# Preparation of the packed edge lists moved into layer 0 and into layer 1's first steps

## What was changed

The prefix sums of the degrees and the flag are computed within layer 0's last steps (two products on TensorE, the arithmetic on VectorE), and the row means of four weights and biases go from layer 0's last steps to its steps 5 and 6. A square root of one column at layer 0's last step loads that function's table. `prepare` keeps clearing the semaphores, and takes the roots and reciprocals that the branch took. The digits, the one-hots, the small products and their evictions go into layer 1's steps -1 to 3, a quarter of the graphs at a time; the DMA of the row ends, their scan and their transposes follow later (steps 6, 7, 6 and 7; before 1, 3, 4 and 6).

```diff
@@ -131,6 +131,11 @@
...
@@ -164,6 +169,10 @@
             @block.gpsimd
             def _(pool):
                 q = Steps(pool, seq_p)
+                pool.memset(below[:, :], 1.0).then_inc(below_ok, 1)
+                pool.wait_ge(below_ok, 1)
+                pool.affine_select(out=below[:, :], in_=below[:, :], compare_op=ALU.is_gt, fill=0.0,
+                                   base=0, pattern=[[1, P]], channel_multiplier=-1).then_inc(below_ok, 1)
...
@@ -262,6 +271,13 @@
...
+                    if n == NG - 3:
+                        pe.wait_ge(below_ok, 2)
+                        pe.wait_ge(flat_ok, 6)
+                        pe.wait_ge(deg_ok, NG)
+                        pe.wait_ge(xT_ok, NG)
+                        pe.matmul(bX[:, 0:B], below[:, :], e.deg[:, :], start=True, stop=True)
+                        pe.matmul(bX[:, P:P + B], e.ones[:, :], e.deg[:, :], start=True, stop=True).then_inc(sum_mm, 1)
                     if n == TURN:
                         pe.wait_ge(late_in, NL)
                         pe.wait_ge(hw_ok, 1)
@@ -305,6 +321,8 @@
                         if l >= 2:
                             act.wait_ge(sum_ok, l - 1)
                         act.activation(sq[:, l % 2, :, :], cur[:, G * l:G * l + G, :], ACT.Square).then_inc(sq_ok, 1)
+                    if n == NG - 1:
+                        act.activation(e.rstd[:, 0:1], e.eps[:, 0:1], ACT.Sqrt).then_inc(root_ok, 1)
                     if n == TURN + 1:
                         act.wait_ge(turn_mm, 1)
                         act.copy(e.Wlr[:, :], bW[:, 0:2 * P + HEADS]).then_inc(turn_ok, 1)
@@ -333,6 +351,22 @@
                             m = v.scalar_tensor_tensor(pr[:, p % 2, g, :], ex[:, p % 2, g, :], rden[:, g:g + 1],
                                                        ain[:, p % 4, g, :], ALU.mult, ALU.add)
                         m.then_inc(pr_ok, 1)
+                    if n == NG - 2:
+                        v.wait_ge(sum_mm, 1)
+                        v.wait_ge(od_mm, NG)
+                        s.add(v.tensor_copy(e.first[:, :], bX[:, 0:B]))
+                        s.add(v.tensor_scalar(e.unmid[:, :], e.deg[:, :], -0.5, -0.5, ALU.mult, ALU.add))
+                        s.add(v.tensor_scalar(e.half[:, :], e.deg[:, :], 0.5, -0.25, ALU.mult, ALU.add))
+                        s.add(v.tensor_reduce(worst[:, 0:1], bX[:, P:P + B], AX.X, ALU.max))
+                        s.add(v.tensor_reduce(worst[:, 1:2], bD[:, :], AX.X, ALU.max))
+                        s.wait()
+                        s.add(v.tensor_scalar(worst[:, 0:1], worst[:, 0:1], float(ECAP), None, ALU.is_gt))
+                        s.add(v.tensor_scalar(worst[:, 1:2], worst[:, 1:2], 0.0, None, ALU.is_gt))
+                        s.add(v.tensor_tensor(e.close[:, :], e.first[:, :], e.deg[:, :], ALU.add))
+                        s.wait()
+                        s.add(v.tensor_tensor(e.unmid[:, :], e.unmid[:, :], e.first[:, :], ALU.subtract))
+                        s.add(v.tensor_tensor(e.general[:, :], worst[:, 0:1], worst[:, 1:2], ALU.max))
+                        s.wait()
                     if has(h):
                         v.wait_ge(s_mm, h + 1)
                         if h >= 2:
@@ -354,10 +388,10 @@
                     if has(l):
                         v.wait_ge(sq_ok, l + 1)
                         v.tensor_reduce(e.sqsum[:, G * l:G * l + G], sq[:, l % 2, :, :], AX.X, ALU.add).then_inc(sum_ok, 1)
-                    if n == NG - 3:
+                    if n == 5:
                         flat(0, e.W2c[:, :], 0, e.W2c[:, :]).then_inc(mean_ok, 1)
                         flat(1, b2r[:, :], 1, e.b2c[:, :]).then_inc(rows_ok, 1)
-                    if n == NG - 2:
+                    if n == 6:
                         flat(2, e.W3[:, :], 2, e.W3[:, :]).then_inc(mean_ok, 1)
                         flat(3, bir[:, :], 3, bic[:, :]).then_inc(rows_ok, 1)
 
@@ -367,70 +401,23 @@
 
     c = ExitStack()
     with c:
...
+        root_ok, rstd_ok = (c.enter_context(nc.semaphore("p_" + k)) for k in ("root_ok", "rstd_ok"))
         with nc.Block() as block:
             @block.gpsimd
             def _(pool):
...
                 for spent in e.spent:
                     pool.sem_clear(spent)
 
...
+            @block.scalar
+            def _(act):
+                act.activation(e.rstd[:, :], e.sqsum[:, :], ACT.Sqrt, bias=e.eps[:, 0:1],
+                               scale=1.0 / P).then_inc(root_ok, 1)
 
             @block.vector
             def _(v):
...
+                v.wait_ge(root_ok, 1)
+                v.reciprocal(e.rstd[:, :], e.rstd[:, :]).then_inc(rstd_ok, 1)
+                v.wait_ge(rstd_ok, 1)
 
 
 class Packed:
...
+        hots = s.SIT[:, 0:2, :, :].rearrange("p t j i -> p (t j i)").bitcast(BF16)
+        digits = s.SIT[:, 2, 0, :].rearrange("p (k g) -> p k g", g=B)
+        parts = s.SIT[:, 2, 2:4, :].rearrange("p j i -> p (j i)").bitcast(I32)[:, 0:3 * B].rearrange("p (k g) -> p k g", g=B)
...
@@ -691,6 +685,11 @@
 
             return m // R + 1
 
+        def hot(n, k):
+            size = B // 4 * (TALL, LOW)[k]
+            base = B // 4 * (TALL + LOW) * n + k * B // 4 * TALL
+            return hots[:, base:base + size].rearrange("p (g d) -> p g d", d=(TALL, LOW)[k])
+
         def pair_bank(pos, k):
             return bU[(pos + k) % 2]
 
@@ -703,12 +702,12 @@
                         if inner or n >= 2:
                             sp.wait_ge(s.c_ok, n - 1)
                         sp.dma_start(s.ain[:, pos % 2, :], e.adj_v[:, n, :]).then_inc(s.a_in[pos % 2], 16)
-                    if n == 1:
-                        sp.wait_ge(spots_ok, 2)
+                    if n == 6:
+                        sp.wait_ge(spots_ok, 4)
                         for k in range(2):
                             sp.dma_start(e.mark_v[HALF_B * k:HALF_B * (k + 1), :].rearrange("g (a b) -> a g b", b=LOW),
                                          spots[:, k, :, :]).then_inc(spots_out, 16)
-                    if n == 3:
+                    if n == 7:
                         sp.wait_ge(spots_out, 32)
                         sp.dma_start(es[:, :], e.mark_v).then_inc(ends_in, 16)
                     if pos == 1 and 1 <= K <= B // R:
@@ -836,7 +835,13 @@
                         gather(0)
                     if A:
                         gather(1)
-                    if n == 6:
+                    if 0 <= n < 4:
+                        pe.wait_ge(hot_ok, 2 * n + 2)
+                        for q in range(B // 4):
+                            d = pe.matmul(ring[0][0:TALL, LOW * q:LOW * (q + 1)], hot(n, 0)[:, q, :], hot(n, 1)[:, q, :],
+                                          start=True, stop=True)
+                        d.then_inc(spot_mm, 1)
+                    if n == 7:
                         pe.wait_ge(rows_ok, 1)
                         transpose_exponentials(ring[2], 0).then_inc(rows_mm, 1)
                         transpose_exponentials(ring[0], 1).then_inc(rows_mm, 1)
@@ -879,8 +884,10 @@
                         pe.wait_ge(s.si_ok, g + 1)
                         if T:
                             pe.wait_ge(at_ok, 2 * K)
-                        if n == 6:
+                        if n == 7:
                             pe.wait_ge(unrow_ok, 2)
+                        if 0 <= n < 4:
+                            pe.wait_ge(spots_ok, n + 1)
                         for k in range(CHUNKS):
                             if S:
                                 pe.wait_ge(w_ok, 3 * m + (k + 1) % 3 + 1)
@@ -909,9 +916,6 @@
             def _(act):
                 normalise_x(act, e, s, 0, 0)
                 start_rows(act, e, s, 0, 0, False)
-                for k in range(2):
-                    act.activation(spots[:, k, :, :], e.wide[2 * k * LOW:2 * k * LOW + ECAP // LOW, 0:HALF_B * LOW].rearrange(
-                        "a (g b) -> a g b", b=LOW), ACT.Copy, scale=-MARK).then_inc(spots_ok, 1)
 
                 def step(K, pos, inner):
                     n = 8 * K + pos
@@ -949,6 +953,11 @@
                         slope(0)
                     if A:
                         slope(1)
+                    if 0 <= n < 4:
+                        act.wait_ge(spot_mm, n + 1)
+                        act.activation(spots[:, n // 2, B // 4 * (n % 2):B // 4 * (n % 2 + 1), :],
+                                       ring[0][0:TALL, :].rearrange("a (g b) -> a g b", b=LOW), ACT.Copy,
+                                       scale=-MARK).then_inc(spots_ok, 1)
                     if soft(n, 6):
                         keep_exponentials(ring[2], 0)
                         keep_exponentials(ring[0], 1)
@@ -1055,11 +1064,11 @@
                     if A:
                         bend(0)
                         bend(1)
-                    if n == 4:
+                    if n == 6:
                         v.wait_ge(ends_in, 16)
```

(33 more changed lines are left out.)

## The computation

```python
x = _layernorm(x + _L0_gnn_ref(x, adj, Wq, Wk, Wv), axis=-1)          # softmax attention, masked by adj, plus adj
x = _layernorm(x + _L1_gnn_ref(x, adj, W_l, W_r, w_attn), axis=-1)    # 8 heads, a score for each edge, softmax over a row's edges
x = _layernorm(x + _L2_gnn_ref(x, adj, W1, b1, W2, b2, gamma, beta))  # a small network for each edge, summed by adj
x = _layernorm(x + _L3_gnn_ref(x, adj, weight, bias), axis=-1)        # normalised adjacency times x @ weight + bias
```

## The kernel as it stood

| what | us |
|---|---|
| time, median of 3 runs (1375.52 to 1377.14) | 1376.66 |
| the profiled execution's own time / its span | 1376.63 / 1374.9 |
| busy in the span: PE, DVE, ACT, POOL | 1239.2, 1122.7, 993.1, 481.5 |
| two pairs of row means on DVE (the helper `flat`) | 101.99 to 103.48, 111.08 to 112.57 |
| PE busy in 115 to 125 us, granted clock | 1.11 of 10, 0.57 |
| PE busy in 125 to 135 us, granted clock | 2.21 of 10, 0.50 |
| PE busy in 135 to 145 us, granted clock | 4.09 of 10, 0.50 |
| PE busy in 145 to 165 us, granted clock | 16.80 of 20, 0.95 |

### Its profile

One profiled execution on the slowest core, in us unless ns is written; L12 is line 12 of the kernel. 1 busy time (PEld: TensorE's weight loads), 2 busy tenths in 40 slices (PEclk: granted clock), 3 DMA queues, 4 the chain that ended last, 5 costly groups with the idle time before them and its releaser, 6 DMA issues. The chain is left out here.

```text
span 1374.9 us, 28236 instructions
## 1 busy us (share of the span) xinstructions
PE 1239.2 (90%) x9211; PEld 1075.1 (78%) x9270; DVE 1122.7 (82%) x2234; ACT 993.1 (72%) x2412; POOL 481.5 (35%) x772
## 2 busy tenths in 40 slices
PE   7992777899999999999998877999999999999777
PEld 6882555788888888888887775888888888888677
DVE  5874688798898979898896765889989898989867
ACT  5771554777777777777776656888888888888745
POOL 2002334565565655556564420000001000011086
PEclk9995899999999999999999998999999999999979
DMA  5310655788888888888887767888778888778144
GB/s 140 93 40 3 214 188 199 265 303 306 291 302 293 303 300 291 307 291 305 291 299 273 254 220 312 318 271 279 274 267 272 275 279 277 262 268 284 41 123 123
DMA packets 132058, 333.20 MB, mean 242 GB/s; under 512 B 14980, under 2 KB 73988, under 8 KB 131908
## 3 DMA queue, kind: packets, MB, share of 16 engines
q1 hardware_dynamic: 131908, 331.33, 69.8%
HBM read 194.64 MB, written 136.64 MB: 241 GB/s over the span
## 5 line engine op out<-in xcount | busy, mean ns | idle before, releaser
L1227 POOL TENSOR_SCALAR c_bb<-bet,deg 128x128 f32<-128x128 f32 x64 | 50.5, 806 | 412.7 <-DVE c_res L1446 412.7
L902 PE MATMUL bank<-b_wt,b_SIT 128*128 128x136 f32 x1280 | 164.6, 284 | 16.6 <-DVE b_wt L1076 12.5
L1256 PE MATMUL wide<-W2c,c_h 128*128 128x128 f32 x1280 | 173.9, 275 | 2.9
L902 PEld LDWEIGHTS bank<-b_wt,b_SIT 128*128 128x128 f32 x1280 | 154.0, 191 | 24.1 <-DVE b_wt L1076 15.0
L1256 PEld LDWEIGHTS wide<-W2c,c_h 128*128 128x128 f32 x1280 | 170.1, 193 | 3.3
L1013 DVE SCALAR_TENSOR_TENSOR b_rl<-duo,b_rh 128x512 fp32r<-128x512 f32 (+1 forms) x192 | 113.1, 594 | 64.2 <-ACT b_rh L927 60.8
L775 POOL TENSOR_TENSOR b_gap<-number,b_unrow 128x1280 bf16<-128x1280 f32 x64 | 150.3, 2349 | 37.8 <-ACT b_far L965 37.8
L927 ACT ACTIVATE b_rh<-duo 128x512 fp32r<-128x512 f32 (+1 forms) x192 | 100.4, 526 | 83.7 <-PE duo L532 83.7
L1386 DVE TENSOR_REDUCE c_var<-c_ysq 128x4 f32<-128x512 f32 (+1 forms) x192 | 113.4, 591 | 42.6 <-ACT c_ysq L1315 42.4
L784 POOL CAST b_put_b<-b_hi 128x8 fp32r<-128x8 f32 x64 | 47.2, 737 | 251.4 <-ACT b_grs L981 132.0
L1076 DVE TENSOR_TENSOR b_wt<-bank,b_aT 128x512 f32<-128x512 f32 (+1 forms) x192 | 103.1, 592 | 30.3 <-PE bank L863 30.3
(11 more groups left out here) (247 smaller groups left out, 3333.7 us busy)
## 6 DMA issues: line engine op xcount, KB each, us to landing
si_d<-b_SI SPq DMA_DIRECT2D x64, 640.0 KB, 3.5
sj_d<-b_SJ SPq DMA_DIRECT2D x64, 640.0 KB, 4.8
b_SJl<-sj_d SPq DMA_DIRECT2D x64, 640.0 KB, 5.2
sit_d<-b_SIT SPq DMA_DIRECT2D x64, 640.0 KB, 6.0
c_SJ<-sj_d SPq DMA_DIRECT2D x64, 640.0 KB, 5.4
c_SI<-si_d SPq DMA_DIRECT2D x64, 640.0 KB, 6.7
c_SIT<-sit_d SPq DMA_DIRECT2D x64, 640.0 KB, 4.3
gr_d<-b_grp SPq DMA_DIRECT2D x64, 96.0 KB, 2.7
```

The costliest lines, as they stand in the source:

```text
L902: d = pe.matmul(ring[1][:, 0:W], s.SIT[:, m % 3, j, :], wt[:, mb, j, :], start=(j == 0), stop=(j == TILES - 1))
L1256: d = pe.matmul(bY[k][:, a:a + P], h[:, k, a:a + P], e.W2c[:, :], start=False, stop=(j == last))
```

## On the chip

Run time went down by 0.83%.

The kernel after takes 1365.39 us in the median of 4 runs (1364.11 to 1367.61), the kernel before 1376.56 (1375.52 to 1377.14) beside it. The ratio is 0.9917, with a 95% interval of 0.9905 to 0.9929: 11.2 us faster, where the forecast time of 1361 meant 15.7. The profiled run of after took 1366.56 us, with a span of 1364.8 us, 10.1 us less than the span before.

A forecast was written before the change was run, and what follows sets the result against it. The prediction took the stretch between layer 0's last sums and layer 1's first scaling as a serial chain behind barriers. It summed 1376.7 - 18.4 + 2.3 = 1360.6 us and predicted 1361, between 1357.5 and 1366.

The forecast's parts named there:

- serial chain behind barriers: Between layer 0's last sums and layer 1's first scaling: work leaving it leaves the end; layer 1 begins 18.4 us earlier.
- The row means: Layer 0's middle: two pairs of 1.5 us moved to earlier steps may push TensorE; 1.5 us allowed together.
- Layer 0's tail: Layer 0's end: without the row means the sums end near 112 us, 113.2 with the means' cost, instead of 115.5.
- The way from the last sum to layer 1: Last sums to layer 1's beginning: barrier 0.5 us, root and reciprocal about 1.0, block end to block start 3.6.
- The roots and the table load: Before layer 1: the table load, begun at 133.83 us, leaves the stretch; root and reciprocal still take about 1.0 us.
- Layer 1's early steps: Layer 1's 7.2 us steps: one-hot quarters of 1.28 us spill about 0.7 us over in three steps; 2.3 us added.
- the small products and their evictions hide: Layer 1's early steps: the products and ScalarE's quarter evictions hide.
- The wait of some 5 us in each of four steps: Layer 1's early steps: one-hots serialise VectorE, TensorE and ScalarE, giving 1379 us; chance of ending slower 0.02.

## Afterwards

### Why the prediction was right in its direction and 4 us too far

The forecast was 1361 us, 15.7 us less than before; the kernel after takes 1365.39 us, 11.2 us less. That is 0.6 us inside the upper end of the range, and two of the four runs lie above it.

**The main cause of the gain.** The forecast said that the stretch between layer 0's last sum and layer 1's beginning is a serial chain behind barriers, and that work taken out of it leaves the end. That was right. The seam, the stretch from the last sum of squares to layer 1's first product for the numbering of edges, shrank from 24.77 to 9.01 us, by 15.8 us, more than the whole gain of 11.2. Put back one at a time, the one-hots and small products lengthen it by 6.6 us, the roots with their table load by 3.3, the row means in layer 0's last steps, behind which GpSimd's pieces of a bias end late, by 2.65, and the prefix sums with the flag by 0.6; together 13.2. The other 2.6 us no single part accounts for. Parts that stood beside each other would go only when several are gone; putting back two at once was not tried.

**The row means.** The forecast allowed 1.5 us for moving two pairs of row means into layer 0's middle, from the copy of its first outputs to the copy of group 13. It was the right mechanism and half the size. TensorE was busy for 48.74 of 49 us there before, and VectorE had about 1 us of slack in a group; each pair takes 1.5 us, and the probabilities behind the first took 1.74 us in place of 1.14 while GpSimd cast the new bias, so that TensorE waited. The middle takes 77.28 us in place of 74.50, 2.78 more, and with the means put back alone it fell to the 74.50 of before. The kernel took 1366.28 us then, a ratio to the kernel before of 0.9915, where the full change has 0.9917: the runs show no gain from this part of the change by itself. Of the Trainium skill, the page "SBUF — State Buffer", section "SBUF: two separate sides", states that a VectorE instruction with two SBUF inputs and a GpSimd instruction that reads SBUF take turns at a shared pair of ports, one of them blocked for the whole instruction of the other. The 1.74 us in place of 1.14 agree with it.

**Layer 0's tail: the step that missed most.** The forecast let the tail, from the copy of group 13 to the last sum, end near 112 us, which needs about 11.2 us; it took 13.53. The forecast has no term for TensorE's clock. In the kernel after, TensorE stands 2.24 us before the tail's last transposes; they and the first four products behind them run at full speed, then the start-to-start distance of a pair of products goes from 0.22 us to 0.43, and it stays so through nearly all of the last group, with the granted clock at 0.50 from 107.7 to 114.3 us. The trace of the kernel before already had such a stretch: after a wait of 4.65 us the products of group 14 ran at 0.50 (103.0 to 109.5 us) and those of the last group at 1.00. A pair of the slow ones, in TensorE's timeline of the kernel before:

```profile
106.31 0.64 PE L250 MATMUL wide<-cen,a_xT 128*128 128x128 f32 x2
```

With ten unused products put into the gap of the kernel after, the granted clock stayed at 1.00 (0.69 in the mean before, from 105 to 112 us), the tail took 10.78 us, and the kernel 1362.57 us, a ratio of 0.9894. So TensorE's clock cost the tail 2.75 us, more than the 2.3 by which the forecast of it missed. The page "TensorE: Matmul & The Clock Gate", section "What's actually happening", of the Trainium skill states that the clock has two levels, 1.2 and 2.4 GHz, that the lower one is the default and that activity releases the higher. The doubled distance of the pairs agrees with it.

**The way from the last sum to layer 1.** The forecast gave 5.1 us to the way from the last sum to layer 1's first scaling on ScalarE: a barrier of 0.5, root and reciprocal 1.0, and 3.6 to get into the branch. It took 6.07. The forecast let the reciprocal end the block ahead of the branch. With GpSimd's semaphore clears shared out over three engines, the seam shrank by 1.19 us to 7.82; so the clears ended the block, and no view counts them as busy. It fits that the prefix sums and the flag, put back into that block, cost 0.6 us of seam, though VectorE worked 1.7 us longer in it.

**The roots and the table load.** Taking them out was worth 3.3 us in the seam; the 1.28 us load and the root behind it stood in the way of all engines. The page "ScalarE: Activation LUTs", section "What ACT_TABLE_LOAD costs", of the Trainium skill states about 1283 ns for the load itself, and the trace has 1.28 us.

**Layer 1's early steps.** The forecast had 2.3 us for the one-hots spilling over: the first four steps take 32.76 us in place of 30.46, 2.3 us more, and 30.52 with the one-hots put back. It is made up a little otherwise than forecast, 0.6 us in each of three steps and 0.5 in the first of the four, where the forecast names 0.7 in each of three. That the small products and their evictions hide was right too: the one-hots alone fill VectorE's idle time in these steps and lengthen three of them from 7.21 to 7.81 us. The wait of some 5 us in each of four steps, for which the forecast gave 1379 us (1358.3 and four times 5 make 1378.3), did not come.

What it did not have is 1.5 us in step 7 (8.97 us in place of 7.50 for the step with the row ends' transposes). TensorE's products of 512 columns go from 0.40 to 0.63 us there, in a step behind the 2.8 us scan on VectorE. Of five variants of the kernel after with the same order of these steps, three had 7.51 or 7.52 us, two 8.96 and 8.98. The granted clock goes with it: from 180 to 192 us it was 0.86 in the mean in the kernel after and the two with the long step, 1.00 in the three with the short one. With the one-hots put back, and with them the older order of the scan and the transposes, a step behind the scan was slow as well (8.62 us in place of 7.20, at 0.50). So it is the clock, and the new order alone does not bring it; why it falls in some traces and not in others was not tried. Whether it explains the spread of the runs of the kernel after (two at 1364.2, two at 1366.6 and 1367.6) was not shown.

In one sum: 16.1 us of gain were added up from the rows, and the trace shows 10.1. The tail takes 2.3 of the difference, step 7's clock 1.5, the means 1.3, the way from the last sum to the first scaling 1.0, and the start of the run 0.4, while layer 1's first product gained 0.65 us more than its first scaling. The 0.4 lies within the scatter of the start, 25.44 to 27.41 us in the eight traces.

### What to carry to other kernels

Work that stands alone between two barriers can be worth nearly its full length where there is idle time to put it: the one-hots' chain of 8.0 us was worth 6.6. But the prefix sums were worth 0.6 of 1.7 us, as what ended the block was something that the profile does not count as busy: look at when the first engine starts behind the barrier, not only at when the last visible instruction ends. VectorE was busy for 81% of layer 0's middle before the change, and there was no room for 1.5 us in one piece, since its slack came in pieces of 1 us and TensorE, which it feeds, had none. And before a pipeline's tail is costed, TensorE's granted clock has to be looked at: here a gap of 2.24 us stood ahead of the last two groups, most of their products were slow, and filling it with unused products was worth more than the row means, the sums and the clears together.

### What the runs showed of the hardware that was not expected

- TensorE's clock fell about a microsecond into a busy stretch (granted clock from 1.00 to 0.50), after an idle gap of 2.24 us ahead of that stretch, and the products took twice as long from then on (0.43 us between pairs, 0.22 before). With the gap filled it did not fall in that stretch.
- Behind one branch the engines do not start together: in the kernel after GpSimd started 2.34 us after the last reciprocal, SyncE 3.06, ScalarE 4.84, and TensorE's first product came 6.44 us after it, 1.2 us after ScalarE's result that it needed. With the block of the roots, and so a barrier, behind the branch, GpSimd, SyncE and ScalarE started within 0.02 us of each other (123.59 to 123.61 us). Why they differ without it was not tried.
- Clearing layer 0's 33 semaphores on one engine, and not on three, held a block up by 1.19 us, without a trace in the busy times.
